# Attention and feed-forward block on eight cores: head variances from one sum over 33 elements, a new call order and more explicit waits

### What is the reference?

```python
# x: 32 x 100 x 512, y = ctx_1024: 32 x 361 x 256, HD = 32, EPS = 1e-06
def _ln(t, w, b):
    m = jnp.mean(t, axis=-1, keepdims=True)
    v = jnp.var(t, axis=-1, keepdims=True)
    return (t - m) * jax.lax.rsqrt(v + EPS) * w + b
...
kv_dca = (y_dca @ Wkv_dca + bkv_dca).reshape(b, DCA, 2, H, HD)
k_dca = _ln(kv_dca[:, :, 0], kn_dca_w, kn_dca_b)
v_dca = kv_dca[:, :, 1]
q = _ln((x @ Wq + bq).reshape(b, s1, H, HD), qn_w, qn_b)
kv = jnp.concatenate([y_main @ Wk + bk, y_main @ Wv + bv], axis=-1).reshape(b, s2, H, 2 * HD)
k = _ln(kv[..., :HD], kn_w, kn_b)
v = kv[..., HD:]
ctx = _attn(q, k, v) + _attn(q, k_dca, v_dca)       # softmax over the 345 main rows and over the 16
x = x + (ctx @ Wo + bo)                              # x was layer-normed (eps 1e-05) ahead of Wq
xq = _act_quant(_rmsnorm(_layernorm(x)))
h = jax.nn.silu(xq @ ternary(w1).T) * (xq @ ternary(w2).T)
out = x + _act_quant(_rmsnorm(h)) @ ternary(w3).T    # w1, w2: 1408 x 512, w3: 512 x 1408
```

### What was edited?

The buffers of squares get a 33rd column for each head, set once by GpSimd to epsilon. ScalarE writes the squares scaled by SCALE (32 to the power -1/2, so the square carries 1/32) into the first 32 columns, and VectorE sums 33 elements; the multiply-add behind each sum is gone (twelve for K, four for Q, one for the small attention). The lists of calls of all four engines and the banks are new throughout, and waits are put in: explicit ones on TensorE for the row maximum and the exponential that read a bank, one for the scaled norm parameters, one for the small constants on GpSimd and some more. TensorE's list has about 70 wait calls more. The parts of the long lists that are left out are of the same kind.

```diff
@@ -114,9 +114,9 @@
         Y = [pair(f"Y{i}", [P, KC * S2], early) for i in range(2)]
         XNT = pair("XNT", [P, QC * S1], early)
         Qb = sb("Qb", [S1, QD], F32, early)
-        QF = sb("QF", [P, QD], F32, early)
+        QF = sb("QF", [P, H, HD + 1], F32, early)
         Kb = [sb(f"Kb{i}", [P, QD], F32, early) for i in range(CH)]
-        Ksq = sb("Ksq", [P, QD], F32, early)
+        Ksq = sb("Ksq", [P, H, HD + 1], F32, early)
         KDT = sb("KDT", [P, NG, DK_ROWS], F32, early)
 
         Bo = sb("Bo", [P, QD], F32, early)
@@ -163,9 +163,9 @@
         sb("gap0", [P, 48], F32, setup)
         wkf = sb("wkf", [P, KC, QD], F32, setup)
         Wkd = sb("Wkd", [P, KC, QD], F32, setup)
-        DKsq = sb("DKsq", [DK_ROWS, QD], F32, setup)
+        DKsq = sb("DKsq", [DK_ROWS, H, HD + 1], F32, setup)
         DK = sb("DK", [DK_ROWS, QD], F32, setup)
-        sb("gap1", [P, 360], F32, setup)
+        sb("gap1", [P, 344], F32, setup)
         wvf = sb("wvf", [P, KC, QD], F32, setup)
         sb("gap2", [P, 352 + 1200], F32, setup)
         Wvd = sb("Wvd", [P, KC, QD], F32, setup)
@@ -394,6 +394,9 @@
             pool.wait_ge(const_ready, 5)
             pool.tensor_tensor(centre[:, :], ident[:, :], blocks[:, :, :].rearrange("p g d -> p (g d)"), ALU.add).then_inc(const_ready, 1)
             pool.memset(kvar[:, :, :], 1.0).then_inc(kvar_set, 1)
+            pool.memset(Ksq[:, :, HD:HD + 1], HEAD_EPS).then_inc(eps_set, 1)
+            pool.memset(QF[:, :, HD:HD + 1], HEAD_EPS).then_inc(eps_set, 1)
+            pool.memset(DKsq[:, :, HD:HD + 1], HEAD_EPS).then_inc(eps_set, 1)
             pool.memset(half[:, :], -0.5).then_inc(const_ready, 1)
 
             def clear_vb():
@@ -407,6 +410,8 @@
                 pool.tensor_tensor(dst, src, half[0:rows, 0:n], ALU.pow).then_inc(ready, 1)
 
             def x_norm(t):
+                if t == 0:
+                    pool.wait_ge(const_ready, 7)
                 pool.wait_ge(x_var, t + 1)
                 need(pool, x_normed, t - 1)
                 rsqrt(xr[t % 2][:, :], xvar[:, :], 1, S1, x_rstd)
@@ order of the calls on GpSimd @@
                 pool.wait_ge(z_mean, t + 1)
                 rsqrt(z_factor(t, INVERSE), z_factor(t, SPREAD), 1, S1, z_inverse)
 
-            clear_vb()
             x_norm(0)
             low_w(Wv, wvf, slice(0, KC), wv_high, 1, v_ready)
             low_y(1)
+            x_norm(1)
             rsqrt_dca()
-            x_norm(1)
-            k_norm(1, 0)
             x_norm(2)
             low_w(Wo, wof, slice(0, 2), wo_high, 1, o_ready)
             low_w(Wo, wof, slice(2, 4), wo_high, 1, o_ready)
+            k_norm(1, 0)
+            clear_vb()
+            low_y(2)
             k_norm(1, 1)
-            low_y(2)
             k_norm(1, 2)
+            k_norm(2, 0)
             q_norm(1)
+            x_norm(3)
             low_y(3)
-            x_norm(3)
-            k_norm(2, 0)
+            k_norm(2, 1)
             q_norm(2)
-            k_norm(2, 1)
             k_norm(2, 2)
             residual(0)
+            residual(1)
             low_ctx(0)
+            residual(2)
             k_norm(3, 0)
             k_norm(3, 1)
-            residual(1)
+            q_norm(3)
+            t_rms(0)
+            residual(3)
             k_norm(3, 2)
-            q_norm(3)
             low_ctx(1)
-            residual(2)
-            t_rms(0)
             t_rms(1)
-            residual(3)
             low_ctx(2)
+            z_rms(0)
             t_rms(2)
             low_ctx(3)
             t_rms(3)
-            z_rms(0)
             z_rms(1)
             z_rms(2)
             z_rms(3)
@@ -609,6 +615,9 @@
             def project_v(b, c, k):
                 if b == 0 and c == 0:
                     pe.wait_ge(v_ready, 1)
+                if c == 0:
+                    pe.wait_ge(y_high, b + 1)
+                    pe.wait_ge(y_low, b + 1)
                 project_y(b, c, k, Wv, v_done)
 
             def turn_r(b, k):
@@ -681,7 +690,7 @@
 
             def up(t, n, w, done, k):
 
-                if n == 0 and w == 0:
+                if n == 0:
                     pe.wait_ge(t_ready, t + 1)
                     if t == 0:
                         pe.wait_ge(f_quant, 2 * W_PIECES)
@@ order of the calls on TensorE, its first part @@
                     mm.then_inc(y_done, 1)
 
             pe.wait_ge(ones_set, 1)
-            warm_up(7, 8)
+            warm_up(0, 8)
             pe.wait_ge(const_ready, 7)
-            turn_bias(4)
-            pe.wait_ge(b_copied, 1)
-            spread_bias(4)
-            warm_up(7, 4)
-            project_k(0, 0, 3)
+            turn_bias(1)
+            spread_bias(2)
+            warm_up(0, 4)
+            project_k(0, 0, 1)
             project_k(0, 1, 0)
-            turn_x(0, 7)
-            project_k(0, 2, 2)
+            pe.wait_ge(k_biased, 1)
+            project_k(0, 2, 1)
             pe.wait_ge(bk_ready, 1)
-            project_dca_k(4)
+            turn_x(0, 2)
+            pe.wait_ge(k_biased, 2)
+            project_dca_k(0)
+            pe.wait_ge(k_biased, 3)
             project_q(0, 1)
-            pe.wait_ge(k_biased, 1)
-            centre_dca_k(3)
-            pe.wait_ge(xt_low, 1)
-            project_v(0, 0, 7)
             pe.wait_ge(dk_step, 2)
-            project_v(0, 1, 4)
-            project_v(0, 2, 6)
-            pe.wait_ge(k_biased, 3)
-            turn_k(0, 0, 2)
-            project_k(1, 0, 5)
+            project_v(0, 0, 0)
             pe.wait_ge(q_biased, 1)
-            project_k(1, 1, 1)
-            turn_k(0, 1, 0)
+            project_v(0, 1, 1)
+            pe.wait_ge(xt_high, 1)
+            centre_dca_k(2)
+            pe.wait_ge(v_copied, 1)
+            project_v(0, 2, 0)
+            pe.wait_ge(v_copied, 2)
+            turn_k(0, 0, 1)
+            project_k(1, 0, 3)
+            turn_k(0, 1, 4)
+            project_dca_v(5)
+            pe.wait_ge(v_copied, 3)
+            turn_q(0, 0)
+            pe.wait_ge(kt_full, 1)
+            turn_k(0, 2, 1)
+            pe.wait_ge(dk_step, 7)
+            turn_dca(2)
             pe.wait_ge(k_biased, 4)
-            turn_k(0, 2, 5)
-            pe.wait_ge(kt_full, 1)
-            project_dca_v(2)
-            pe.wait_ge(dk_step, 7)
-            turn_dca(3)
-            pe.wait_ge(kt_full, 2)
-            turn_q(0, 0)
+            project_v(1, 0, 3)
+            pe.wait_ge(qt_full, 1)
+            turn_x(1, 0)
             pe.wait_ge(kt_full, 3)
-            turn_x(1, 5)
+            pe.wait_ge(dkt_full, 1)
+            scores(0, 0, 0, 1)
+            scores(0, 0, 1, 6)
             pe.wait_ge(dv_copied, 1)
+            scores(0, 1, 0, 4)
+            pe.wait_ge(v_copied, 4)
+            project_k(1, 1, 3)
+            pe.wait_ge(xt_low, 2)
+            pe.wait_ge(xt_high, 2)
+            project_q(1, 0)
+            pe.wait_ge(s_max, 1)
+            pe.wait_ge(p_exp, 1)
+            turn_x(2, 1)
+            pe.wait_ge(p_exp, 2)
             project_k(1, 2, 2)
-            pe.wait_ge(v_copied, 3)
-            scores(0, 0, 0, 6)
-            pe.wait_ge(qt_full, 1)
+            pe.wait_ge(q_biased, 2)
+            turn_p(0, 0, 0, 0)
             pe.wait_ge(k_biased, 5)
-            scores(0, 0, 1, 0)
-            pe.wait_ge(xt_low, 2)
-            project_q(1, 5)
-            pe.wait_ge(dkt_full, 1)
-            scores(0, 1, 0, 3)
-            pe.wait_ge(p_exp, 2)
-            scores(0, 1, 1, 6)
+            turn_k(1, 0, 3)
+            pe.wait_ge(s_max, 3)
+            pe.wait_ge(p_exp, 5)
+            turn_p(0, 0, 1, 4)
             pe.wait_ge(k_biased, 6)
-            turn_k(1, 0, 2)
-            pe.wait_ge(p_exp, 4)
-            turn_p(0, 0, 0, 0)
-            pe.wait_ge(q_biased, 2)
-            project_v(1, 0, 5)
+            turn_p(0, 0, 2, 2)
+            project_v(1, 1, 6)
             pe.wait_ge(pt_copied, 1)
-            turn_p(0, 0, 1, 0)
+            pe.wait_ge(xt_low, 3)
+            pe.wait_ge(xt_high, 3)
...
@@ -1145,7 +1224,7 @@
 
             def square_dca(k):
                 act.wait_ge(dk_step, DK_CENTRED)
-                act.activation(DKsq[:, :], S[k][0:DK_ROWS, :], ACT.Square).then_inc(dk_step, 1)
+                act.activation(DKsq[:, :, 0:HD], heads(S[k][0:DK_ROWS, :]), ACT.Square, scale=SCALE).then_inc(dk_step, 1)
 
             def root_k():
                 act.wait_ge(k_var, CH)
@@ -1193,17 +1272,19 @@
 
             def square_q(t):
                 act.wait_ge(q_centred, t + 1)
-                need(act, q_sum, t)
-                act.activation(QF[0:S1, :], Qb[:, :], ACT.Square).then_inc(q_squared, 1)
+                need(act, q_var, t)
+                act.activation(QF[0:S1, :, 0:HD], heads(Qb[:, :]), ACT.Square, scale=SCALE).then_inc(q_squared, 1)
 
             def square_k(b, c):
                 n = CH * b + c
                 act.wait_ge(k_biased, n + 1)
-                need(act, k_sum, n)
```

(350 more changed lines are left out.)

1026 lines of the change are left out of this document (438 added, 588 removed).

### What does the profiler show before the change?

One profiled execution on the slowest core, in us unless ns is written; L12 is line 12 of the kernel. 1 busy time (PEld: TensorE's weight loads), 2 busy tenths in 40 slices (PEclk: granted clock), 3 DMA queues, 4 the chain that ended last, 5 costly groups with the idle time before them and its releaser, 6 DMA issues.

```text
span 182.1 us, 3899 instructions; the slowest of 8 cores (179.9 to 182.1 us)
## 1 busy us (share of the span) xinstructions
PE 169.5 (93%) x1356; PEld 119.8 (66%) x1356; DVE 159.9 (88%) x357; ACT 155.0 (85%) x342; POOL 77.1 (42%) x54
## 2 busy tenths in 40 slices
PE   7897898799899998999999999999999999999990
PEld 7866576366666685776767776867567777666650
DVE  1589989999998999999999999987899999999941
ACT  3255158999999999999999999999999999788880
POOL 7010566799699236783762696005000002111110
PEclk9999999999999999999999999999999999999997
DMA  5898999620111305800000056610000000000033
GB/s 131 214 328 191 312 301 301 257 64 5 30 59 30 136 6 166 318 2 2 0 4 0 4 160 184 228 67 7 2 0 0 4 4 0 0 0 0 0 95 90
DMA packets 8404, 16.84 MB, mean 92 GB/s; under 512 B 2774, under 2 KB 3798, under 8 KB 8384
## 3 DMA queue, kind: packets, MB, share of 16 engines
q1 hardware_dynamic: 8380, 16.58, 29.9%
q10 hardware_dynamic: 4, 0.00, 0.0%
HBM read 15.63 MB, written 0.82 MB: 90 GB/s over the span
## 4 chain that ended last, share of the span: by engine, by line
PE 53%; DVE 20%; ACT 10%; issue 6%; DMA 4%; POOL 3%; ACTq 1%; SPq 0%; DVEq 0%
PE Z L511 12%; PE Z L690 11%; PE Z L642 7%; PE Z L635 7%; PE Z L714 4%; DMA Yf<-yT 4%; ACT Pb L1249 4%; PE Z L653 4%; ACT W L1128 3%; DVE nmax L1731 2%; DVE kvar L1713 2%; POOL kr L407 2%; DVE Kb L1721 2%; DVE Kb L1706 2%; PE Z L704 2%
## 5 line engine op out<-in xcount | busy, mean ns | idle before, releaser
L407 POOL TENSOR_TENSOR kr<-kvar,half 128x16 f32<-128x16 f32 (+1 forms) x9 | 29.1, 3237 | 15.5 <-DVE kvar L1715 15.3
L1249 ACT ACTIVATE Pb<-Z,nmax 100x345 f32<-100x345 f32 x64 | 34.9, 558 | 0.6 <-DVE nmax L1731 0.4
L1731 DVE TENSOR_REDUCE nmax<-Z 100x2 f32<-100x690 f32 x32 | 27.7, 866 | 0.0
L642 PEld LDWEIGHTS Z<-ident,Pb 100*128 100x128 f32 (+1 forms) x192 | 19.0, 147 | 7.9 <-issue 3.3
L642 PE MATMUL Z<-ident,Pb 100*128 100x100 f32 (+1 forms) x192 | 23.3, 254 | 0.2
L1263 ACT ACTIVATE PTs<-Z 128x400 f32<-128x400 f32 (+1 forms) x48 | 22.9, 515 | 0.1
L690 PE MATMUL Z<-W,XQT 128*100 128x512 fp8e4 (+1 forms) x96 | 21.7, 361 | 0.1
L635 PE MATMUL Z<-KT,QT 32*100 32x361 f32 x128 | 18.1, 499 | 0.0
L1128 ACT ACTIVATE W<-RAW,wscale 128x1408 int8<-128x1408 f32 x12 | 17.9, 1510 | 0.0
L1120 ACT ACTIVATE W<-RAW 128x1408 fp8e4<-128x1408 f32 x12 | 16.6, 1383 | 0.0
L690 PEld LDWEIGHTS Z<-W,XQT 128*100 128x100 bf16 x96 | 11.2, 124 | 6.2 <-issue 1.5
(11 more groups left out here) (201 smaller groups left out, 455.6 us busy)
## 6 DMA issues: line engine op xcount, KB each, us to landing
RAW<-w1r SPq DMA_DIRECT2D x4, 704.0 KB, 16.0
RAW<-w2r SPq DMA_DIRECT2D x4, 704.0 KB, 6.4
RAW<-w3r SPq DMA_DIRECT2D x4, 704.0 KB, 4.1
Yf<-yT SPq DMA_DIRECT2D x4, 361.0 KB, 8.1
wqf<-wq SPq DMA_DIRECT2D x2, 512.0 KB, 8.7
wof<-wo SPq DMA_DIRECT2D x1, 1024.0 KB, 11.9
XC<-x SPq DMA_DIRECT2D x4, 200.0 KB
out<-OUT SPq DMA_DIRECT2D x4, 200.0 KB
```

What stands on the lines that cost most here:

```text
L407: pool.tensor_tensor(dst, src, half[0:rows, 0:n], ALU.pow).then_inc(ready, 1)
L642: mm = pe.transpose(S[k][0:ROWS[c], j * S1:j * S1 + S1], Pb[0:S1, g % 2, j, c * P:c * P + ROWS[c]], ident[0:S1, 0:S1])
L1249: act.activation(Pb[0:S1, g % 2, j, :], S[k][0:S1, 0:MAIN], ACT.Exp, bias=nmax[b % 2][:, h:h + 1], accum_out=rsum[b % 2][:, h:h + 1]).then ...
L1731: dve.tensor_reduce(nmax[b % 2][:, h:h + 2], Z[0:S1, k:k + 2, 0:MAIN], X, ALU.max, negate=True).then_inc(s_max, 1)
```

### How long did it take before?

| | us |
|---|---|
| Three runs | 184.77, 185.23, 185.21; median 185.21 |
| Span of the profiled execution, slowest core | 182.1 |
| Spans of the eight cores | 179.9 to 182.1 |
| TensorE, matmuls | 169.5 busy (93%) |
| VectorE | 159.9 busy (88%) |
| ScalarE | 155.0 busy (85%) |
| GpSimd | 77.1 busy (42%) |

### Did it help?

New time over old: 1.0103, so slower.

The changed kernel takes 186.59 us, the median of 14 runs, against 184.97 us for the kernel before, also of 14. The ratio is 1.0103, with a 95% interval of 1.0073 to 1.0133, so it is slower by 1.0%, 1.9 us. The profiled execution of the changed kernel took 185.69 us.

A forecast was written before the change was run, and what follows sets the result against it. TensorE and VectorE share the limit: matmuls set the pace from 80 to 160 us, VectorE's chain early. Saving 1 to 3 us, say 2, with the order adding or taking one or two, nets 1.8: 183.4 us, range 180.9 to 186.3.

The forecast's parts named there:

- the early part: Before 40 us, TensorE idle 6.05 us, waits passing through VectorE; removing multiply-adds there gains 1.0 us, or 3.0.
- The saving: Seventeen multiply-adds off VectorE, 3.0 us busy at the median, 4.9 with the long one; gain 1 to 3 us, say 2.
- the one multiply-add of 2.16 us: One kvar operation on VectorE took 2156 ns against a median of 174; if a true cost, the gain before 40 us is 3.0 us.
- The order: New lists of calls: more waits before TensorE's calls, its last 22 us hold 4.5 us idle; adds or takes a microsecond or two.
- The rival named: Added waits hold TensorE where 99.7% busy: about seventy at 40 ns, 2.8 us against a gain of 1; 187.0 us; slower 0.27.

### Why was the prediction wrong?

The forecast was 183.4 us, faster by 1.8; the kernel took 186.59 us against 184.97 for the one before, a ratio of 1.0103 (1.0073 to 1.0133), slower by 1.9 us.

**The cause.** The changed kernel waits for its loads. Its lists of calls reach the third x tile on VectorE some 3 to 4 us earlier than those of before, on five of eight cores ahead of its landing (waits of 1.2 to 1.6 us), and from there to the last output every core needs 145.3 to 146.0 us, so a late core stays late: spans of 180.0 to 183.8 us, and the slowest core is the time. Late loads could turn the gain into a loss because the new order had already spent 2.4 us of what the sums save. With 1 MB of weights less to load ahead of that tile the changed kernel took 183.41 us and the kernel before, cut in the same way, 184.19 us on the same chip: the change is then faster, and the loss, which was measured apart from these runs, is gone. Moving the tile ahead of the output weights instead made ScalarE wait for those weights, up to 3.8 us, and the kernel took 189.4 us; it is the stream of loads that is late, not one of them. The tile's load is issued behind the output weights, and the Trainium skill, in "DMA: Bandwidth & Descriptors", section "Queues, rings and completion order", says that each DMA engine takes the descriptors of a ring in order; the traces agree, as with 1 MB less ahead of the tile no core waited for it, where five had waited 1.2 to 1.6 us.

**The step that failed.** The prediction took the early part to be bound by VectorE: time taken from it before 40 us was to be time gained. It had no term for loads, though in the first 40 us of the slowest core of before the DMA engines are busy for about 80%. VectorE time saved ahead of a load that lands when it lands is turned into a wait. The page of the profile showed only the slowest core of before, whose longer waits for loads were over after 11 us (1.9 us for the first y tile, 3.9 for the Q weights); cores 1, 3 and 5 did wait later, on ScalarE, for the second y tile (1.4 to 2.35 us) and the output weights (1.4 to 2.0 us), and that was to be had from the trace.

**The saving was under-sized.** The prediction gave 1 to 3 us for taking seventeen multiply-adds from VectorE, from 5 us of busy time at most. With the sums alone in the old order, four cores ended at 177.6 to 178.2 us, where the kernel before with 1 MB less to load has 180.9 to 182.3: about 3.7 us from middle to middle, on two chips. Against its one core at 179.9 us it is 1.7 to 2.3. In the new order it is again 3.7 us in the middle: six cores with the multiply-adds, which did not wait for the x tile, ended at 183.4 to 184.5 us, and eight without them, with 1 MB less to load, at 180.2 to 180.9. Some 3 us of that lie ahead of GpSimd's fourth root for x, near 60 us, so the early part does count most, as the prediction had it. With all loads the slowest core got almost none of it, 182.2 us against 182.1 in the old order, and the kernel gained 0.3% (ratio 0.9974, 0.9943 to 1.0005). The guess that the one multiply-add of 2.16 us might be a true cost was right. It is on the chain that ended last, and it is GpSimd that stretches it (slowest core of before; start and length):

```profile
18.62 2.16 DVE L1715 TENSOR_SCALAR kvar<-kvar 128x16 f32<-128x16 f32 x1
```

```profile
18.32 2.43 POOL L404 TENSOR_TENSOR Wvlow<-wvf,Wvhigh 128x1024 fp32r<-128x1024 f32 x1 [5.84 <-ACT Wvhigh L1132]
```

On all eight cores a multiply-add of kvar ends 0.02 to 0.04 us after this subtraction, wherever it began: 2.13 to 2.16 us where it began at 18.0 to 18.6, 0.31 to 1.05 us where it began after 19.1; the core at 179.9 us is the one held for 0.31. In the new order with the old variances three multiply-adds on every core end so, each 0.02 to 0.05 us after a subtraction of GpSimd: near 18 us (1.0 to 2.3 us long), 37 us (1.2 to 2.7) and 45 us (0.45 to 0.47), where most take 0.17. Together they took 2.7 to 4.9 us on a core, the larger part of what the sums save there; that they make up the saving is read from the traces. The Trainium skill, in "SBUF — State Buffer", section "Who interferes with whom", says that a `tensor_scalar` in a two-port mode and a GpSimd instruction take a shared port pair as a whole, the later one blocking, while a `tensor_reduce` never contends; the multiply-adds held here, for up to 2.16 us in the kernel before, agree, and no sum of kvar took more than 0.70 us in the changed kernel.

**The order was sized at plus or minus one or two microseconds, and entered the forecast at almost nothing.** It costs more. With the old variances the new order took 187.61 us, 3.3 more than before on the same chip (ratio 1.0189, 1.0146 to 1.0232), and even the cores that did not wait for the third x tile stood at 183.4 to 184.5 us, where the profile of before has 179.9 to 182.1. With the new variances, the best core is at 180.0 us in the new order and at 177.6 in the old, 2.4 us apart. 1.66 us of that is more idle time of TensorE between 60 and 80 us, where it waits 1.0 us for VectorE's norm of the third Q and 0.7 us for an exponential whose row maxima stand behind other VectorE work; that is a reading of two traces, not a run.

**The rival named was not the one.** The prediction gave the way to the slower side as added waits, 40 ns each. Without 28 of them the time from the third x root to the end stayed at 145.1 to 145.7 us on six of eight cores, against 145.3 to 146.0 with them; the other two had waited longest for the output weights (0.95 and 1.39 us): a wait that has long been met costs TensorE nothing that can be seen here. The other 40 or so of the added waits were not taken out; that they cost nothing is not shown.

So in a core whose loads are there the change is worth some 1 to 1.5 us (3.7 from the sums, 2.4 back by the order; 0.8 in the time of the kernel with 1 MB less to load), and late loads on the slowest of eight cores turn this into a loss of 1.9.

### What carries over to other kernels?

Look at all cores, not only at the slowest: when the same list of calls ends at 180.0 us on one and 183.8 on another, set the same instruction side by side until the lag starts, and what ended the wait there is the cause. Before crediting time taken from an engine in the opening stretch, compare the moment at which it will come to each loaded tile with the moment at which the tile lands on the latest core, and leave the lists room for the difference. When order and arithmetic change together, time both corners alone: here the order alone was +3.3 us and the sums alone -0.6.

### What did the hardware show that was not expected?

The same load lands at quite different moments on the eight cores of one chip, all of which run the same list: in the changed kernel core 3 found the third x tile landed at 30.03 us, and core 6 had to wait for it until 33.76. A multiply-add of 128 x 16 elements, whose median is 0.17 us, took 2.16 us beside a GpSimd subtraction and ended just after it. From GpSimd's third root for x to the last output the lists of calls ran without play: 141.8 us on eight cores of the kernel before with 1 MB less to load, 145.2 to 145.3 us on eight cores of the changed one with the same loads.
